# Retention and mixture of experts: a root by ScalarE with a Newton step, eight scatters a sequence, and two shared jobs moved behind the routed ones

### What does this kernel compute?

```python
x = x + 0.5 * ffn(layernorm(x))        # layer 1 of the experts
x = x + retention(layernorm(x))
x = x + 0.5 * ffn(layernorm(x))        # layer 2, the same weights

# retention: 32 sequences of 256 tokens, 128 channels, 16 heads
scores = einsum('bhtd,bhsd->bhts', q, k) * mask          # causal, decaying
denom  = clip(abs(scores).sum(-1, keepdims=True), 1.0, 50000.0)
ret    = einsum('bhts,bhsv->bthv', scores / denom, v)
ret    = ret * rsqrt(mean(ret * ret, axis=-1, keepdims=True) + EPS)
out    = ((x @ W_g + b_g) * ret) @ W_o + b_o

# ffn: 8192 tokens, 128 -> 512 -> 128
shared = gelu(xf @ Wfc_s + bfc_s) @ Wproj_s + bproj_s
gate   = top 2 of softmax(xf @ Wr) of 8 experts, normalised to a sum of 1
routed = sum over e of (gelu(xf @ Wfc[e] + bfc[e]) @ Wproj[e] + bproj[e]) * gate[:, e]
out    = shared + routed
```

### What does the change do?

The power on GpSimd becomes a reciprocal on VectorE (of -0.5 times the norm), a square root on ScalarE and four small operations on GpSimd, a Newton step: with a = -0.5 norm and y = sqrt(-0.5 / a), it is y (a y y + 1.5). In the last eight sequences GpSimd issues eight scatters a sequence, so all 64 of the first half lie in the retention. In layer 2 six shared jobs come first and ten last. The statistics and shifted rows of the last two tiles, which were made beside jobs 0 and 1, are made before the jobs. The steps that choose the second half's experts stand beside jobs 3 to 7 (were 3 to 9).

```diff
--- before.py
+++ after.py
@@ -46,15 +46,14 @@
 HALF_TILES = TILES // 2
 UP_SETS, STAGES = 3, 3
 TURN_AT, SPLIT_AT = (3, 1), 4
-COUNT_AT, PLACE_AT = (14, 5), (16, 7)
-ROUTING_STEPS = ({12: 7, 13: 6, 15: 1, 17: 12, 18: 12, 19: 12}, {3: 5, 4: 8, 6: 1, 8: 18, 9: 18})
-SHARED_FIRST = (TILES, 8)
+COUNT_AT, PLACE_AT = (14, 5), (16, 6)
+ROUTING_STEPS = ({12: 7, 13: 6, 15: 1, 17: 12, 18: 12, 19: 12}, {3: 5, 4: 8, 5: 1, 6: 17, 7: 19})
+SHARED_FIRST = (TILES, 6)
 BESIDE = (HALF_TILES, TILES - 2)
 RESTORED = (14, 15, 8, 9, 10, 11, 12, 13)
 LATE_SEQS, LATE_BY = 28, 4
 LATE_COUNT, LATE_PLACE, LATE_SCATTER = 21, 22, 24
-LATE_EACH = 4
-LATE_FIRST = LATE_EACH * (SEQS - LATE_SCATTER)
+LATE_EACH = 8
 LATE_STEPS = {**{(20, p): 2 for p in range(6)}, (20, 6): 1, (21, 6): 1, (22, 3): 1, (22, 6): 2, (22, 7): 4, (23, 0): 4, (23, 1): 4,
               (23, 2): 4, (23, 3): 3, (23, 4): 3, (23, 5): 2, (23, 6): 2, (23, 7): 3}
 CAUSAL = 3 * P
@@ -697,17 +696,20 @@
         dve.tensor_tensor(up[:, 1, :], stage[e % STAGES][:, 0:HID], up[:, 0, :].bitcast(F32), ALU.subtract)
         dve.tensor_tensor(down_lo[:, e, :], stage[e % STAGES][:, HID:], down_hi[:, e, :].bitcast(F32), ALU.subtract).then_inc(w_lo_done, 1)
 
+    def shift_rows(dve, layer, t):
+        dve.wait_ge(rstd_done, nth_beside(layer, t) + 1)
+        if t >= BESIDE[layer] + 2:
+            dve.wait_ge(xn_done, SUB * (t - 1))
+        dve.scalar_tensor_tensor(shifted[t % 2][:], mv[t % 2][:, :, 0], -1.0, rstd[t % 2][:], ALU.mult, ALU.mult)\
+           .then_inc(shift_done, 1)
+
     def vector_between(dve, layer, i, routing):
-        t = BESIDE[layer] + i + layer
-        if t < TILES:
+        t = BESIDE[layer] + i
+        if layer == 0 and t < TILES:
             row_stats(dve, layer, t)
-        t = BESIDE[layer] + i - (1 - layer)
-        if BESIDE[layer] <= t < TILES:
-            dve.wait_ge(rstd_done, nth_beside(layer, t) + 1)
-            if t >= BESIDE[layer] + 2:
-                dve.wait_ge(xn_done, SUB * (t - 1))
-            dve.scalar_tensor_tensor(shifted[t % 2][:], mv[t % 2][:, :, 0], -1.0, rstd[t % 2][:], ALU.mult, ALU.mult)\
-               .then_inc(shift_done, 1)
+        t = BESIDE[layer] + i - 1
+        if layer == 0 and BESIDE[layer] <= t < TILES:
+            shift_rows(dve, layer, t)
         if layer == 0 and 2 <= i - SPLIT_AT < EX + 1:
             split_weights(dve, i - SPLIT_AT - 1)
         for _ in range(ROUTING_STEPS[layer].get(i, 0)):
@@ -924,6 +926,9 @@
         known = TB * LATE_SEQS - HALF
         dve.scalar_tensor_tensor(shifted_late[:, 0:known], mv_late[:, HALF:TB * LATE_SEQS, 0], -1.0, rstd_late[:, HALF:TB * LATE_SEQS],
                                  ALU.mult, ALU.mult).then_inc(shift_late, 1)
+        dve.wait_ge(m["ret_updated"], SEQS)
+        row_stats(dve, 1, BESIDE[1] + 1)
+        shift_rows(dve, 1, BESIDE[1])
 
     def normalise(dve, t):
         dve.wait_ge(rstd_done, t + 1)
@@ -980,6 +985,8 @@
 
         mine, routing = of_layer[layer], choose_and_place(dve, 2 * layer + 1)
         split_x(mine[0])
+        if layer == 1:
+            shift_rows(dve, 1, BESIDE[1] + 1)
         for i, job in enumerate(mine):
             if i + 1 < len(mine):
                 split_x(mine[i + 1])
@@ -1029,13 +1036,17 @@
         for k in ks:
             if q == 0 and k % 5 == 3 and k // 5 < HALF_TILES:
                 row_scale(pool, layer, HALF_TILES + k // 5)
-            if q == 2 and k in (LATE_FIRST, LATE_FIRST + 4):
-                row_scale(pool, layer, BESIDE[1] + (k > LATE_FIRST))
             pool.indirect_dma_start(m["x_slot_rows"][half], slots_of(half, k), xn_rows(half * HALF + k // 2), None)\
                 .then_inc(scattered[half], 16)
 
+    def late_scales(pool):
+
+        for t in range(BESIDE[1], TILES):
+            row_scale(pool, 1, t)
+
     def pool_scatter(pool, q, ks=range(BLOCKS)):
-        scatter_rows(pool, q, ks)
+        if ks:
+            scatter_rows(pool, q, ks)
         rows = slice(q % 2 * HALF, (q % 2 + 1) * HALF)
         pool.wait_ge(gap_done, q + 1)
         pool.tensor_tensor(egap[:, rows], euler[:, rows], gap[:, rows], ALU.pow).then_inc(egap_done, 1)
@@ -1066,7 +1077,7 @@
             "vector_jobs": vector_jobs, "pool_route": pool_route, "pool_scatter": pool_scatter, "pool_gather": pool_gather,
             "gathers": gathers, "late_turn": late_turn, "late_score": late_score, "late_place": late_place, "late_cleared": late_cleared,
             "late_placed": late_placed, "late_take": late_take, "late_vector": late_vector, "late_stats_of": late_stats_of, "late_pool": late_pool,
-            "vector_resume": vector_resume}
+            "vector_resume": vector_resume, "late_scales": late_scales}
 
 
 def retention_programs(nc, m, late):
@@ -1093,7 +1104,7 @@
     pick = sb("pick", [P, 32 + QUADS - 1])
     eps = sb("eps", [P, TB])
     half_neg = sb("half_neg", [P, TB])
-    power = sb("power", [P, TB * HEADS])
+    root, inverse, one_half = sb("root", [P, TB * HEADS]), sb("inverse", [P, TB * HEADS]), sb("one_half", [P, TB * HEADS])
     v = [sb(f"v{i}", [P, TB, PAIRS, 3, VD]) for i in range(2)]
     parts = sb("parts", [P, 2, 2, SEQ], F32R)
     x_hi = [sb(f"x_hi{i}", [P, SEQ], F32R) for i in range(2)]
@@ -1135,9 +1146,10 @@
     sums_taken, sums_turned = sem("sums_taken"), sem("sums_turned")
     r_evicted, r_back, r_taken, square_done = sem("r_evicted"), sem("r_back"), sem("r_taken"), sem("square_done")
     norm_step, root_done, r_gated, norm_applied = sem("norm_step"), sem("root_done"), sem("r_gated"), sem("norm_applied")
+    refine_step = sem("refine_step")
     gated_turned, gated_t_done, out_done, x_updated = sem("gated_turned"), sem("gated_t_done"), sem("out_done"), m["ret_updated"]
     jobs_over = 16 * JOBS
-    STATS, NORM = 2 * TB, 4
+    STATS, NORM, REFINE = 2 * TB, 5, 4
 
     def first(b):
         return b == 0
@@ -1420,6 +1432,10 @@
                 act.wait_ge(out_done, b - 1)
             act.activation(square[:], t_ps, ACT.Square).then_inc(square_done, 1)
 
+        def take_root(b):
+            act.wait_ge(norm_step, NORM * (b + 1))
+            act.activation(root[:], inverse[:], ACT.Sqrt, scale=-0.5).then_inc(root_done, 1)
+
         def take_sums(b):
             act.wait_ge(summed, QUADS * (b + 1))
             if not first(b):
@@ -1435,8 +1451,11 @@
         def sequence(b, par):
             for p in range(PAIRS):
                 take_off(b, p)
-                if p == 0 and not first(b):
-                    magnitudes(b - 1, 3)
+                if p == 0:
+                    if after(b, 1):
+                        take_root(b - 2)
+                    if not first(b):
+                        magnitudes(b - 1, 3)
                 if p == 1:
                     magnitudes(b, 0)
                     if after(b, 2):
@@ -1464,17 +1483,19 @@
             round_qk(b)
         for b in range(seqs):
             sequence(b, b % 2)
+        take_root(seqs - 2)
         magnitudes(seqs - 1, 3)
         evict_r(seqs - 1)
         take_sums(seqs - 1)
         take_gated(seqs - 3)
         take_r(seqs - 1, 1)
+        take_root(seqs - 1)
         take_gated(seqs - 2)
         take_gated(seqs - 1)
 
     def vector_prepare(dve):
         dve.memset(half_neg[:], -0.5)
-        dve.memset(power[:], -0.5)
+        dve.memset(one_half[:], 1.5)
         dve.memset(eps[:], LN_EPS).then_inc(preset, 1)
         for i in range(2):
             dve.memset(v[i][:, :, :, 1, :], 0.0)
@@ -1561,7 +1582,7 @@
             dve.tensor_scalar(denom[:].rearrange("p (j k i) -> p j i k", j=TB, i=4), taken, DENOM_LO, DENOM_HI,
                               ALU.max, ALU.min).then_inc(norm_step, 1)
             dve.wait_ge(norm_step, base + 1)
-            dve.scalar_tensor_tensor(denom[:], denom[:], RMS_EPS, denom[:], ALU.mult, ALU.mult).then_inc(norm_step, 1)
+            dve.scalar_tensor_tensor(denom[:], denom[:], -0.5 * RMS_EPS, denom[:], ALU.mult, ALU.mult).then_inc(norm_step, 1)
 
         def norm_power(b):
             base = NORM * b
@@ -1571,12 +1592,14 @@
                 dve.wait_ge(norm_applied, b)
             dve.tensor_reduce(ssum[:], square[:].rearrange("p (h d) -> p h d", d=VD), AX.X, ALU.add).then_inc(norm_step, 1)
             dve.wait_ge(norm_step, base + 3)
-            dve.scalar_tensor_tensor(ssum[:], ssum[:], 1.0 / VD, denom[:], ALU.mult, ALU.add).then_inc(norm_step, 1)
+            dve.scalar_tensor_tensor(ssum[:], ssum[:], -0.5 / VD, denom[:], ALU.mult, ALU.add).then_inc(norm_step, 1)
+            dve.wait_ge(norm_step, base + 4)
+            dve.reciprocal(inverse[:], ssum[:]).then_inc(norm_step, 1)
 
         def norm_apply(b, par):
             wide = r_sb[par][:].rearrange("p (h d) -> p h d", d=VD)
             dve.wait_ge(r_gated, b + 1)
-            dve.wait_ge(root_done, b + 1)
+            dve.wait_ge(refine_step, REFINE * (b + 1))
             dve.tensor_tensor(wide, wide, ssum[:].unsqueeze(2).to_broadcast([P, TB * HEADS, VD]), ALU.mult)\
```

(25 more changed lines are left out.)

### Where does the old version spend its time?

How to read it: one execution, slowest core, us unless ns; L and a number is a source line. 1 busy time by engine, 2 the same in 40 slices (tenths; PEclk the granted TensorE clock), 3 DMA queues, 4 the chain that set the end, 5 groups by cost and what they waited for, 6 DMA issues and landing times.

```text
span 1482.9 us, 31229 instructions
## 1 busy us (share of the span) xinstructions
PE 1298.0 (88%) x10776; PEld 1024.3 (69%) x10776; DVE 1096.8 (74%) x2353; ACT 1008.9 (68%) x1860; POOL 929.4 (63%) x772
## 2 busy tenths in 40 slices
PE   5698899989999499999999989996798999999950
PEld 5476678868877367777777666775687888888840
DVE  5777867655878588889888887873677666888862
ACT  1376568877887277777777657774677888888620
POOL 2288506883565368888856548886635882566476
PEclk9999999999999599999999999997999999999985
DMA  9614436765765454544534424431135775776122
GB/s 288 185 38 153 141 117 190 233 180 172 216 204 155 137 172 144 165 156 150 171 115 144 138 95 148 140 133 44 37 95 166 206 221 163 215 227 202 49 74 77
DMA packets 204989, 224.54 MB, mean 151 GB/s; under 512 B 17824, under 2 KB 159520, under 8 KB 204832
## 3 DMA queue, kind: packets, MB, share of 16 engines
q1 hardware_dynamic: 146208, 167.98, 37.0%
q0 software_dynamic: 16384, 33.59, 7.4%
q10 hardware_dynamic: 42240, 20.98, 4.7%
HBM read 132.29 MB, written 90.19 MB: 150 GB/s over the span
## 4 chain that ended last, share of the span: by engine, by line
PE 44%; DVE 8%; issue 5%; ACT 5%; POOL 2%; DMA 1%; ACTq 0%; POOLq 0%; DVEq 0%; SPq 0%
PE psum L1232 6%; PE psum L1267 6%; PE psum L1252 5%; PE psum L474 3%; PE psum L493 3%; PE psum L495 3%; PE psum L494 3%; PE psum L476 3%; PE psum L475 3%; PE psum L1307 2%; DVE ret_masked L1550 2%; ACT ffn_h L617 2%; PE psum L1203 1%; PE psum L458 1%; PE psum L506 1%
## 5 line engine op out<-in xcount | busy, mean ns | idle before, releaser
L1060 POOL DMA_INDIRECT ring<-y_slots,slot x256 | 283.3, 1107 | 194.9 <-DMA y_slots<-ffn_y_rows 79.7
L969 DVE TENSOR_TENSOR ffn_h_lo<-ffn_h,ffn_h_hi 128x1024 fp32r<-128x1024 f32 x224 | 274.5, 1226 | 7.8
L1034 POOL DMA_INDIRECT x_slots<-ffn_xn_late,slot x128 | 159.4, 1245 | 128.1 <-DVE slot L874 89.7
L617 ACT ACTIVATE ffn_h<-psum,ffn_w_up 128x512 f32<-128x512 f32 (+1 forms) x384 | 214.9, 616 | 20.8 <-PE psum L476 16.3
L959 DVE TENSOR_TENSOR ffn_x_lo<-psum,ffn_x_hi 128x512 fp32r<-128x512 f32 x112 | 77.3, 690 | 177.7 <-ACT ffn_x_hi L592 177.4
L1406 ACT ACTIVATE ret_absed<-ret_masked 128x1536 f32<-128x1536 f32 x128 | 189.8, 1483 | 1.9 <-PE psum L1267 0.8
L1034 POOL DMA_INDIRECT x_slots<-xn_early,slot x128 | 145.4, 1136 | 62.0 <-issue 33.8
L1550 DVE TENSOR_TENSOR ret_masked<-psum,ret_mask 128x512 f32<-128x512 f32 x256 | 174.5, 682 | 12.5 <-PE psum L1232 11.8
L1669 POOL TENSOR_TENSOR ret_ssum<-ret_ssum,ret_power 128x32 f32<-128x32 f32 x32 | 173.8, 5430 | 15.2 <-DVE ret_ssum L1574 15.1
L1400 ACT ACTIVATE ret_masked<-psum 128x256 f32<-128x256 f32 x256 | 98.4, 384 | 120.1 <-DVE ret_masked L1550 119.5
L967 DVE CAST ffn_h_hi<-ffn_h 128x1024 fp32r<-128x1024 f32 x224 | 155.1, 693 | 5.3 <-PE psum L495 4.9
(11 more groups left out here) (198 smaller groups left out, 3069.1 us busy)
## 6 DMA issues: line engine op xcount, KB each, us to landing
ffn_w_up<-up_rows SPq DMA_DIRECT2D x96, 514.0 KB, 4.3
qk_copies<-ret_parts SPq DMA_DIRECT2D x128, 256.0 KB
ret_qk<-qk_copies SPq DMA_DIRECT2D x32, 1024.0 KB
ffn_xj<-x_slots SPq DMA_DIRECT2D x80, 256.0 KB, 4.4
y_slots<-ffn_y_rows ACTq DMA_DIRECT2D x80, 256.0 KB
x_slots<-ffn_y_rows SPq DMA_DIRECT2D x40, 256.0 KB, 4.1
up_rows<-ffn_w_down SPq DMA_DIRECT2D x8, 512.0 KB, 4.2
ring<-y_slots,slot POOLq DMA_INDIRECT x256, 2.9
```

Source lines behind the costliest of these rows:

```text
L617: last = act.activation(to[:, cols], up_ps[c % UP_RING][:, cols], ACT.Gelu_apprx_tanh, bias=added[:, c:c + 1])
L969: dve.tensor_tensor(h_lo[s][:], buf[:], h_hi[s][:].bitcast(F32), ALU.subtract).then_inc(lo_done, 1)
L1034: pool.indirect_dma_start(m["x_slot_rows"][half], slots_of(half, k), xn_rows(half * HALF + k // 2), None)\
L1060: pool.indirect_dma_start(ring[:, k % G_RING, :], None, m["y_slot_rows"][half], slots_of(half, k % BLOCKS))\
```

### What were the times without the change?

| what | value |
|---|---|
| time, median of 3 runs (lowest, highest) | 1486.21 us (1485.35, 1486.6) |
| profiled execution: time, span | 1484.72 us, 1482.9 us |
| TensorE busy (share of the span), mean granted clock | 1298.0 us (88%), 0.956 |
| VectorE, ScalarE, GpSimd busy | 1096.8 (74%), 1008.9 (68%), 929.4 us (63%) |
| chain that ended last, by engine | PE 44%, DVE 8%, issue 5%, ACT 5%, POOL 2% |
| start of GpSimd's `ret_veps` (L1650) in two successive sequences | 928.45, 943.90 us |
| TensorE busy of 15 us from 925, 940 | 14.70, 14.71 us |
| TensorE busy of 10 us from 1010, 1020, 1030, 1040, 1050, 1060 | 6.06, 5.03, 7.04, 5.15, 7.05, 10.00 us |
| granted clock in the same six stretches | 0.86, 0.50, 0.78, 0.83, 1.00, 1.00 |
| TensorE busy of 10 us from 1410, 1420, 1430 | 10.00, 8.44, 0.04 us |

### What happened to the run time?

The edit hardly moved the run time (-0.47%).

The changed kernel takes 1480.81 us (median of 8 runs, 1476.71 to 1485.13) against 1488.07 us for the kernel before on the same chips (8 runs, 1485.35 to 1490.62): a ratio of 0.9953, 95% interval 0.9937 to 0.997, or 7 us faster.

The account below looks back on a forecast made before the run. The prediction gave three places their own limits: the GpSimd-VectorE ring in late sequences, TensorE's waits for ScalarE starting layer 2, and GpSimd's gathers in the tail. 9 - 3 - 7 - 10 = -11, with 1 to 2 us kept: 1477 us, range 1465 to 1489.

Parts of the forecast that it names:

- the late sequences: Last eight sequences of the retention: four more scatters each leave some 2 us in each of five sequences, +9 us.
- the last root: End of the retention: the bare 5.4 us root is replaced by about 2.4 us of small steps, -3 us.
- the 1 to 2 us kept for small costs: Allowance for the reciprocal and the extra waits in 32 sequences, 1 to 2 us.
- the tail: GpSimd's gathers after TensorE is done: eight of 39 fewer left, at 1.26 us each, -10 us.
- the short root: Late sequences: the 5.4 us root lies behind rstd_late, where GpSimd waits anyway, so shortening it frees nothing.
- The start of layer 2: First two jobs of layer 2: TensorE's holdups of 4.9 and 3.0 us, from ScalarE awaiting shifted rows, go, -7 us.
- The ring: Late sequences: GpSimd takes VectorE's statistics and returns rstd_late, about 1.1 us to spare; four more scatters put in 5.2 us.
- The forecast's strongest way to the other side: Late sequences: VectorE catches up nothing, five sequences get 4 us longer, clock falls, +25 us, 1491 us; chance of slower 0.19.

### Why was the prediction right, and where a step of it was not?

The direction and the size came out: 9 us faster were forecast from 1486.2 us, 7 us were measured. The cause is a sum of opposed pieces, and one of them was sized at little more than half. That the total came so near is in part luck: the late sequences cost nearly 8 us more than forecast and the last root gave 1 us less, so the two profiles lie only 3.8 us apart. Layer 2 gained 1 us more, the 1 to 2 us kept for small costs turned up nowhere else, and the other 3 us up to the measured 7 are no piece of the forecast: the profiled execution of the kernel before was 3 us faster than its median.

**The main cause.** Two pieces shorten the kernel by 18 us in the profiles. With six shared jobs first in layer 2 the gathers behind TensorE's last work take 40.3 us, 50.4 before; with eight jobs first again the tail was 50.4 us. With the statistics of the last tiles ahead of the jobs, TensorE's waits of 4.9 and 3.0 us for ScalarE vanish and layer 2 is 8.3 us shorter up to TensorE's last work; put back beside the jobs they cost 12 us. Layer 2 starts 14.6 us later, which takes most of this back: the late sequences with their eight scatters cost 16.7 us and the short root returns 2.1 us behind them. The scatters lie in a ring between GpSimd and VectorE (GpSimd waits for VectorE's statistics, VectorE for GpSimd's `rstd_late`), and with `rstd_late` made ahead of half of them, no work less, the kernel took 1469.6 us, 12 us less than the changed one.

**The tail (forecast -10 us): right**, and for the reason given. Eight gathers fewer at 1.26 us each are 10.1 us, and 10.1 us were measured. The time of the whole kernel moved by 7 us (4 to 11 by the intervals) when this was undone; in the profile of that run layer 2 was 3.7 us shorter up to TensorE's last work.

**The start of layer 2 (forecast -7 us): right in the cause, low in the size.** The two waits are 7.8 us and are gone. Undoing it cost 12 us (8 to 15 by the intervals); in the profile 7.6 us of this is idle time and 3.7 us slower matmuls. In the first three stretches of 10 us of layer 2 the granted clock was 0.73, 0.66 and 0.83 with the waits and 0.79, 1.00 and 1.00 without. The matmuls of 512 columns follow each other at 0.43 us from 1046.7 us on, after the pause at the end of the retention, and at 0.23 us from 1050.5 us on. Between the two kernels themselves the stretch shrank by 8.3 us, and there not all of it is these two waits: TensorE also waited 3.4 us less for `ffn_x_lo`, which no run separated from the move of the steps that choose the experts.

**The last root (forecast -3 us): smaller, -2.1 us from the last mask to layer 2.** The root went from 5.6 to 2.0 us, better than the 2.4 us forecast. But VectorE has an addition and the statistics ahead of the product that needs it, and the product starts 3.9 us after the sum, so 1.7 us are gained there. With the new root alone in the kernel before the same stretch shrank by 2.0 us (21.9 for 23.9 us).

**The late sequences (forecast +9 us): the step that failed.** The ring was seen, its size was not: they cost 16.7 us at the retention's last mask. The scatters put 5.1 us into a sequence, as forecast. The forecast then took off 1.1 us that VectorE had to spare before it reads `rstd_late`, and about 2 us that it would catch up in its own waits, so that 2 us would stay (in five sequences, 10 us rather than 9). The 1.1 us did vanish. Of the waits, the one for ScalarE (1.6 us) vanished too, but the one for TensorE grew, from 0.9 to 1.2 us where the granted clock was 1.00 and to 1.9 us where it was lower. So VectorE caught up 1.3 or 0.6 us in its waits and not 2, and a sequence grew by 2.7 us (15.5 to 18.1) or 3.4 us (to 18.9). The wait for TensorE cannot be caught up, because it now hangs on `rstd_late` itself: VectorE makes the next mask only behind the read, ScalarE copies behind that mask, TensorE's scores (L1244) wait 2.3 us for this copy, and the output that VectorE adds to x (L1319) stands behind those scores. Its eight matmuls took 1.16 us at the higher clock and 1.89 us in the sequence that had lost clock.

The rest is the first of the sequences. Its `rstd_late` comes 6.3 us later at once, of which 1.3 us were there before its first scatter, so it gives back nothing. The next four gaps grew by 3.9, 3.4, 2.5 and 2.7 us, the last two not at all. Two other kernels with the same ring and a higher clock in these sequences, the ones with eight shared jobs first and with the statistics beside the jobs, grew by 5.4 us in the first gap and 2.9 us in the second, and by 15.1 us up to the last mask.

**Small costs (forecast 1 to 2 us).** With the new root alone the kernel before became 3 us slower (1 to 6 by the interval), not faster. In the sequences the root costs next to nothing, since the power stood where GpSimd would wait anyway. Up to 970 us five gaps of the late sequences add up to 0.5 us more. Layer 2 took 6.3 us more up to TensorE's last work, with the same waits, as TensorE was busy for 6.7 us more with the same matmuls at a lower clock. Something that the forecast had not is a table load: the Trainium skill, page "ScalarE: Activation LUTs", section "What ACT_TABLE_LOAD costs", states about 1283 ns for a load. The trace agrees: 1.28 us, ahead of the first gelu of layer 2. It runs after ScalarE's wait for TensorE and not in it. That it costs time here is not shown: the second job starts 6.9 to 7.0 us after the first with the load (6.3 before), but 7.2 us with the power back in GpSimd and no load.

**What the root is for here.** Within the change it counts: with the power back in GpSimd and all else kept, the kernel took 1498.4 us, 17 us more than the changed one, as GpSimd then needs 19.4 us for each late sequence and never waits for the statistics. The forecast had the short root free nothing in the late sequences; that holds with four scatters in each (15.5 us with either root), not with eight.

**The rivals.** That GpSimd is overloaded by the scatters, or that their transfers are in the way, falls with the run that only turned the order round: same scatters, same transfers, 12 us less. That the power held the sequences up in the kernel before falls with the root alone: 15.5 us a sequence either way. The forecast's strongest way to the other side, a ring without any catching up (4 us more in each of five sequences) and with the clock falling in the gaps, came nearer than thought: the first three gaps grew by 6.3, 3.9 and 3.4 us, and the clock was 0.96, 0.81 and 0.89 in the three stretches of 15 us from 900 us on.

Open: why TensorE's clock is lower in layer 2 with the root alone, and whether it would be in another execution, is not settled. No run split the 0.6 us a sequence that stay when `rstd_late` is made early between the reciprocal and the stretched L1595. No run put four scatters back alone, so their 16.7 us rest on the two traces and on the run with the order turned round.

### What carries over to other kernels?

Where two engines hand results to each other once in a round, lay the round out as a ring and add up what stands between taking and giving on each side; work with no reader in the round (here scatters) belongs behind the hand-over, not ahead of it, even on an engine that has idle time (GpSimd 2 of 15 us here, before the change). A wait on such a way counts as slack only if what ends it does not itself start from the hand-over: here the way from `rstd_late` to the next statistics ran through ScalarE and TensorE, and could shrink from 7.0 to 4.5 us and no further. A tail of single gathers is shortened by putting independent work behind their producers, and statistics that a first job needs are cheapest in the pause before it.

### What did the runs show of the hardware?

- A VectorE operation with two inputs in SBUF stretches when GpSimd works beside it. L1595 (128x32) takes 0.19 us alone and 0.89 to 0.92 us in five sequences of the run with `rstd_late` ahead of four scatters, each time ending as GpSimd's product L1687 (1.29 us) ends: 937.89 and 937.83 us. The Trainium skill, page "GPSIMD Engine Reference", section "Specifications", says that the two engines share SBUF interfaces and that VectorE instructions with two SBUF inputs are among those that contend. The trace agrees for this one.
- GpSimd's power on 128x32 takes 5.4 us, on 128x4 1.0 us (once 1.4), on 128x2 mostly 0.7 us; a product or sum on 128x32 mostly takes 0.25 us.
- With and after pauses TensorE's granted clock can fall to 0.5, the lower of its two levels (1.2 of 2.4 GHz). In the kernel before it was busy for 5.03 us of the 10 us from 1020 us on, at 0.50, and the next three stretches had 0.78, 0.83 and 1.00.
- Layer 2 can differ by what the clock does and nothing else: the kernel before and the one with the root alone have the same waits there (18.1 us up to 1250 us), two against six stretches of 10 us below 1.00, and TensorE is busy for 376.1 and 382.8 us. Three kernels with the statistics ahead of six shared jobs (the changed one, the one with `rstd_late` early, the one with the power back) took 389.6, 389.5 and 390.0 us.
